# Small unused tiles that shift the SBUF addresses of a matmul kernel's operands

**Profile.** The page is one execution under the profiler, slowest core; times in us unless marked ns, Lnnn a source line. Parts: engine busy times, 40 slices in busy tenths (PEclk is TensorE's granted clock), DMA queues, the critical chain, the costliest instruction groups (busy, mean ns, idle before and its releaser), DMA issues.

```text
span 229.0 us, 2557 instructions; the slowest of 8 cores (227.8 to 229.0 us)
## 1 busy us (share of the span) xinstructions
PE 222.6 (97%) x994; PEld 184.4 (80%) x994; DVE 193.5 (85%) x214; ACT 118.7 (52%) x135; POOL 20.4 (9%) x16
## 2 busy tenths in 40 slices
PE   8799999999999999999999999999999999999992
PEld 7588888888888888888888888888888888888881
DVE  3589989797099999998899999999999999843763
ACT  2359696553156765763324865655555566310422
POOL 0002300000000000000003006600000000005022
PEclk9999999999999999999999999999999999999999
DMA  7899974006999685773501943414150000000013
GB/s 175 269 327 342 325 248 163 0 3 173 279 312 323 215 284 175 258 218 152 183 0 25 277 138 112 139 44 122 66 183 0 0 3 0 0 0 0 3 46 137
DMA packets 10285, 32.74 MB, mean 143 GB/s; under 512 B 801, under 2 KB 929, under 8 KB 8226
## 3 DMA queue, kind: packets, MB, share of 16 engines
q1 hardware_dynamic: 10274, 32.58, 44.6%
HBM read 31.53 MB, written 1.05 MB: 142 GB/s over the span
## 4 chain that ended last, share of the span: by engine, by line
PE 93%; DMA 3%; DVE 1%; issue 1%; ACT 0%; POOL 0%; SPq 0%; POOLq 0%; ACTq 0%
PE bank L268 29%; PE bank L267 29%; PE bank L269 29%; DMA xw_s<-xw_in 3%; PE bank L284 1%; PE bank L292 1%; PE bank L288 1%; PE bank L402 0%; PE bank L399 0%; PE bank L406 0%; SPq L232 0%; DVE y L845 0%; DVE stats L853 0%; POOLq L90 0%; POOL rs L582 0%
## 5 line engine op out<-in xcount | busy, mean ns | idle before, releaser
L267 PE MATMUL bank<-qp_h,hi 128*128 128x512 f32 x128 | 49.8, 389 | 0.0
L268 PE MATMUL bank<-qp_l,hi 128*128 128x512 f32 x128 | 49.8, 389 | 0.0
L269 PE MATMUL bank<-qp_h,lo 128*128 128x512 f32 x128 | 49.8, 389 | 0.0
L267 PE MATMUL bank<-p_h,hi 128*128 128x512 f32 x124 | 48.2, 389 | 0.0
L268 PE MATMUL bank<-p_l,hi 128*128 128x512 f32 x124 | 48.2, 389 | 0.0
L269 PE MATMUL bank<-p_h,lo 128*128 128x512 f32 x124 | 48.2, 389 | 0.0
L595 DVE TENSOR_TENSOR lo<-raw,hi 128x1024 fp32r<-128x1024 f32 x34 | 41.9, 1240 | 0.1
L443 ACT ACTIVATE hi<-raw 128x1024 fp32r<-128x1024 f32 x34 | 35.4, 1046 | 6.1 <-DMA raw<-keyT_in 6.1
L508 ACT ACTIVATE mag<-t_s 128x1024 f32<-128x1024 f32 (+1 forms) x17 | 17.2, 1012 | 33.3 <-DVE t_s L700 33.3
L524 ACT ACTIVATE p_h<-t_s 128x1024 fp32r<-128x1024 f32 (+1 forms) x17 | 17.2, 1010 | 32.7 <-PE bank L269 32.6
L700 DVE TENSOR_TENSOR t_s<-bank,adj_s 128x1024 f32<-128x1024 f32 (+1 forms) x17 | 19.6, 1156 | 10.9 <-DMA adj_s<-adj_in 7.4
(11 more groups left out here) (101 smaller groups left out, 249.6 us busy)
## 6 DMA issues: line engine op xcount, KB each, us to landing
raw<-keyT_in SPq DMA_DIRECT2D x8, 1024.0 KB, 10.7
adj_s<-adj_in SPq DMA_DIRECT2D x8, 1024.0 KB, 8.8
raw<-value_in SPq DMA_DIRECT2D x8, 1024.0 KB, 6.4
xw_s<-xw_in SPq DMA_DIRECT2D x2, 512.0 KB, 8.9
wk_s<-Wk_in SPq DMA_DIRECT2D x4, 256.0 KB, 9.4
raw<-WmT_in SPq DMA_DIRECT2D x1, 1024.0 KB, 16.9
raw<-Wv_in SPq DMA_DIRECT2D x1, 1024.0 KB, 8.7
y<-x_in SPq DMA_DIRECT2D x1, 1024.0 KB, 7.0
```

What stands on the lines that cost most here:

```text
L267: pe.matmul(dst, ah, bh, start=start, stop=False, skip_group_check=True)
L268: pe.matmul(dst, ah, bl, start=False, stop=False, skip_group_check=True)
L269: return pe.matmul(dst, al, bh, start=False, stop=stop, skip_group_check=True)
```

**Timings so far.**

- median of 3 runs: 230.59 us (230.46 to 230.74)
- profiled execution, span of its slowest core: 229.0 us
- spans of its 8 cores: 227.8 to 229.0 us
- TensorE matmul busy: 222.6 us, 97% of the span, 994 instructions
- TensorE weight load busy: 184.4 us, 80%
- VectorE busy: 193.5 us, 85%
- ScalarE busy: 118.7 us, 52%
- GpSimd busy: 20.4 us, 9%
- granted TensorE clock, slowest core: 1.000 of full speed

**Reference program.**

```python
q = x @ Wq.T + bq                                   # x, key, value: 4096 x 512
k = key @ Wk.T + bk
v = value @ Wv.T + bv
s = (q @ k.T) / 64 * adj                            # adj: 4096 x 4096, zeros and ones
s = where(abs(s) < 1e-5, -1e9, s)
h = (softmax(s, axis=-1) @ v) @ Wm.T + bm
out = layernorm(x + h)
```

**Change tried.** Seven unused tiles are allocated between groups of tiles. Nothing reads or writes them; two of them lie in the inner stack `early`. The instructions, their order and the waits stay as they are, and only addresses in SBUF change. Relative to `hi` and `lo`, modulo 2048 bytes, `qp` and `o` now begin at 32, `wvm` at 64, `wk`, `wq` and `p` at 128, `xt` at 224, `wm` at 256 and `q` at 320.

```diff
+        sb("gap_raw", [200], F32, ctx)
         raw = [sb(f"raw{k}", [PIECES, W]) for k in range(SLOTS)]
         hi = [sb(f"hi{k}", [PIECES, W], F32R) for k in range(SLOTS)]
         lo = [sb(f"lo{k}", [PIECES, W], F32R) for k in range(SLOTS)]
...
+        sb("gap_qp", [8], F32, ctx)
         with ExitStack() as score_phase:
             qp_h, qp_l = (sb(n, [C, ROWS], F32R, score_phase) for n in ("qp_h", "qp_l"))
...
         o_h, o_l = sb("o_h", [C, ROWS], F32R), sb("o_l", [C, ROWS], F32R)
+        sb("gap_wvm", [8], F32, ctx)
         wvm_h, wvm_l = sb("wvm_h", [C, D], F32R), sb("wvm_l", [C, D], F32R)
...
+        sb("gap_early", [16], F32, ctx)
         with ExitStack() as early:
             wk_s = sb("wk_s", [C, D], F32, early)
             wk_h, wk_l = (sb(n, [C, D], F32R, early) for n in ("wk_h", "wk_l"))
...
             wq_h, wq_l = (sb(n, [C, D], F32R, early) for n in ("wq_h", "wq_l"))
+            sb("gap_xt", [24], F32, early)
             xt_h, xt_l = (sb(n, [C, ROWS], F32R, early) for n in ("xt_h", "xt_l"))
+            sb("gap_q", [24], F32, early)
             q_h, q_l = (sb(n, [C, ROWS], F32R, early) for n in ("q_h", "q_l"))
             q_bk = sb("q_bk", [C, ROWS], F32, early)
         p_h, p_l = sb("p_h", [P_RING, ROWS], F32R), sb("p_l", [P_RING, ROWS], F32R)
+        sb("gap_wm", [32], F32, ctx)
         with ExitStack() as before_y:
             wm_h = sb("wm_h", [C, D], F32R, before_y)
```

**Outcome.** Change in run time: +2.5%.

| | before | after |
|---|---|---|
| median, same chip, 4 runs each | 230.53 us (230.38 to 230.74) | 236.25 us (236.17 to 236.32) |
| ratio, after to before | | 1.0248 (95% interval 1.0236 to 1.026) |
| profiled execution, span of the slowest core | 229.0 us | 234.5 us |
| TensorE matmul busy | 222.6 us, 97% | 228.8 us, 98% |
| VectorE busy, ScalarE busy | 193.5, 118.7 us | 193.5, 118.7 us |

The kernel became 5.72 us slower, with the same 2557 instructions at the same granted clock.

The account below looks back on a forecast made before the run. TensorE was taken to bound the kernel nearly from end to end; 230.59 us before plus 0 for the new addresses gave 230.6 us, 8 times in 10 between 229.4 and 231.2.

Parts of the forecast that it names:

- TensorE bounds it end to end: Whole kernel: the three lines of the product helper hold 87% of the chain that ended last.
- addresses could act only through the pace of matmuls: No instruction or wait changes, so only matmul pace matters, or transfers and other engines, which have slack in long stages.
- a fixed cost of changing weights: All matmuls: 13.3 ns over the columns' 213.3 ns looks independent of addresses, so the new addresses add 0 us; not proven.
- would vary with the phase between them: Expected of a clash of two reading streams; the pace was the same for weights 0, 512, 1024 or 1536 bytes away.
- That is all that the addresses could give back: Surplus over the columns, summed over about 960 matmuls: some 12.8 us, the most the addresses could return.
- the strongest case against its own: Long products: equal low address bits make reads clash; new distances save 3.4 us, about 227.2 us; chance of faster 0.23.
- is one amount per matmul, whatever its length: Surplus over the columns: 13.3 ns at 512 columns, 12.5 ns at 256 columns in the last product.
- some tenths for shifted destinations of transfers: Gaps shift transfer destinations; only the first transfer, 3% of the chain, is exposed, allowed some tenths of a us.

**Why the prediction was wrong.**

**The main cause.** TensorE loads the weights of one matmul while the matmul before streams its moving tile, and the pace of a product with 512 columns depends on how far apart weights and moving tile lie in each partition. At multiples of 256 bytes, as before, a matmul begins every 226.7 ns; at 32, 96, 128 and 192 bytes, as the change has it, every 233 to 233.4 ns. Some 900 matmuls with 512 columns times 5.9 to 6.7 ns make 5.9 us, and the kernel went from 230.53 to 236.25 us, 5.72 more. With all seven gaps resized for distances of 256 bytes it took 230.70 us; with 32 bytes in the 384 matmuls of the score product alone, 233.2 us, and only that product was slower; with all operands moved together by 800 bytes, 230.41 us; with `raw`, `mag` and `t_s`, tiles of the other engines, moved by 32 bytes against unmoved operands in the long products, 230.75 us.

**What bounds the kernel: right.** The prediction said that TensorE bounds it end to end and that addresses could act only through the pace of matmuls. Both hold: the chain after is nearly the same, VectorE and ScalarE are busy for the same 193.5 and 118.7 us, and TensorE's busy time grew from 222.6 to 228.8 us.

**The step that failed.** The prediction found 13.3 ns a matmul over the 213.3 ns of its columns, saw them constant over weight slices at 0, 512, 1024 and 1536 bytes, and took them for a fixed cost of changing weights, since a clash of two reading streams "would vary with the phase between them". So its sum had 0 us for the new addresses, where the runs show 5.7. The kernel before sampled one phase alone: all those distances are 0 modulo 512. A quantity can't be called independent of what was never varied. Over the same 213.3 ns, a matmul of 512 columns takes 13.3 ns more at 0 and at 256 bytes, 15 to 16 at 64 and 19 to 21 at the other distances tried. The prediction did say that distances below 512 bytes occur nowhere in the trace; it then gave a slower kernel a chance of only 0.13.

**"That is all that the addresses could give back": one-sided.** The prediction counted 12.8 us over the columns of all matmuls, read them as the most that could be won, and took a gain, 227.2 us, as the strongest case against its own. The trace bounded a gain and said nothing of a loss. The mechanism of that case, a clash of weight reads and moving reads set by their low address bits, fits the runs, but with the wrong sign: the old layout was already at the cheapest pace found for 512 columns, and every other distance tried was as fast (256 bytes) or slower. So the range ended at 231.2 us, 5 us short.

**The surplus over the columns "is one amount per matmul, whatever its length": true only of the old layout.** Before, it was 13.3 ns at 512 columns and 13 ns at 256. At a distance of 32 bytes it rose to 19.9 ns at 512 columns and fell to 11.1 at 256 (119.7 to 117.8 ns from start to start).

**Transfers and the first stage: right.** The prediction allowed some tenths for shifted destinations of transfers. Moving everything by 800 bytes left the time at 230.41 us against 230.55 beside it, one execution each.

**A statement that points the same way as the failed step.** The Trainium skill, in "TensorE: Matmul & The Clock Gate", section "Step-by-step: what each phase is for", states that TensorE has two independent SBUF read ports and that "Loading the next tile's weights doesn't steal SBUF read bandwidth from the running matmul." This case's traces don't agree: with the same instructions at the same granted clock, putting the moving tile 32 bytes further from the weights in the score product alone lengthened its step from 226.7 to 233.3 ns a matmul.

**What stays open.** How a clash is priced. When only the low parts of the blocks were moved by 32 bytes, one load in three was displaced, yet the kernel took 235.90 us and the mean step in the score product was 233.3 ns, as if all were displaced. From start to start, the matmul that streamed during the displaced load took 239.3 ns instead of 226.7, the one that then used those weights 228.4, and the one before both 232.2. The largest of these supports a clash between a load and the matmul then streaming, rather than between a matmul and its own weights; that it is a clash of reads is argued, not shown, and the growth of the one before both isn't explained. Whether the 13.3 ns left at the best distances are a clash as well, or a fixed cost, no run here tells. A distance that beats the old one at 512 columns was not found among 32, 64, 96, 128, 160, 192, 224 and 256.

**What to carry to other kernels.**

In a kernel bound by a stream of float32r matmuls of 512 columns with new weights for each, keep the bases of weights and moving tiles equal modulo 256 bytes, and recheck after adding any small tile ahead of them. Here 32 bytes ahead of the moving tile of 384 matmuls cost 2.7 us of 230, and 32 bytes ahead of the low half alone of the weights of 816 matmuls cost 5.3 us. When a pace seems independent of something, first ask which values of it the trace contains; and when a change can act only through one rate, price a rise of that rate as well as a fall.

**What the runs showed of the hardware.**

The step of a float32r matmul of 128x128 by 512 columns at a granted clock of 1.00, by the distance from weights to moving tile modulo 256 where a product has one distance alone: 226.7 ns at 0 in the long products; 233.2 to 233.3 at 32; 228.8 to 228.9 at 64, in three products and at two sets of absolute addresses; 233.0 at 96; 232.4 to 233.4 at 128; 234.1 at 160; 233.0 at 192; 233.3 at 224. The price isn't monotonic. At 256 columns 32 bytes were cheaper than 0, 117.8 against 119.7 ns. These rows show the latter after the change: 15 steps take 1.77 us, 118 ns each, where 12 took 1.43 us before, 119.2 ns each. 14 records are left out.

```profile
227.10 0.19 PEld L275 LDWEIGHTS bank<-wvm_l,o_h 128*128 128x128 f32 x1
...
228.87 0.19 PEld L275 LDWEIGHTS bank<-wvm_l,o_h 128*128 128x128 f32 x1
```

VectorE's splits of the blocks didn't react to the new addresses: one took 1240 ns before and 1241 after. The splits of the probabilities, in their form of 1024 elements, fell from 1346 to 1313 ns. They fell to 1297 ns as well when only `lo` was moved and their own tiles kept their addresses modulo 2048, so the addresses of their own tiles don't explain it; no run tells what does.
